# A recommender tower in steps of a quarter unit: one-sample pair products, and gathers that wait for a gram

**Profiler page.** One profiled execution on the slowest core, in us unless ns is written; L12 is line 12 of the kernel. 1 busy time (PEld: TensorE's weight loads), 2 busy tenths in 40 slices (PEclk: granted clock), 3 DMA queues, 4 the chain that ended last, 5 costly groups with the idle time before them and its releaser, 6 DMA issues.

```text
span 692.1 us, 9152 instructions
## 1 busy us (share of the span) xinstructions
PE 599.8 (87%) x3275; PEld 448.1 (65%) x3275; DVE 468.7 (68%) x680; ACT 308.9 (45%) x677; POOL 427.8 (62%) x420
## 2 busy tenths in 40 slices
PE   0447779888999899998999899998999899989777
PEld 0425656656777677876776677767686677656645
DVE  4266886958786768677777878676876877786100
ACT  1112454535455545545454554544454545454211
POOL 5777777777777777777777777777777720000000
PEclk9979999989999999999999999999999999999979
DMA  7811121111212121212112111212121200000000
GB/s 230 311 25 25 26 48 30 45 30 26 53 25 68 26 52 24 67 26 52 28 35 56 33 45 25 67 26 52 26 52 26 52 11 11 17 18 10 27 1 0
DMA packets 28540, 31.23 MB, mean 45 GB/s; under 512 B 9928, under 2 KB 20944, under 8 KB 28112
## 3 DMA queue, kind: packets, MB, share of 16 engines
q0 software_dynamic: 13312, 13.66, 10.1%
q1 hardware_dynamic: 15168, 16.99, 7.4%
q10 hardware_dynamic: 16, 0.01, 0.0%
HBM read 23.28 MB, written 0.01 MB: 34 GB/s over the span
## 4 chain that ended last, share of the span: by engine, by line
PE 57%; POOL 15%; DVE 12%; issue 9%; ACT 6%; DMA 1%; SPq 1%; ACTq 0%
POOL emb L248 15%; PE bank_z L367 11%; PE bank_m L402 11%; PE bank_h L379 10%; PE bank_y L353 7%; PE bank_u L342 5%; PE bank_t L327 5%; PE bank_m L410 4%; DVE tt L796 3%; DVE tt L813 2%; DVE ssum L803 2%; PE bank_t L319 2%; ACT sq L533 1%; PE bank_m L418 1%; ACT zbig L550 1%
## 5 line engine op out<-in xcount | busy, mean ns | idle before, releaser
L248 POOL DMA_INDIRECT emb<-in_tables,ids x416 | 427.6, 1028 | 130.3 <-issue 126.2
L367 PEld LDWEIGHTS bank_z<-tt 128*128 128x128 f32 x1024 | 136.1, 194 | 56.3 <-issue 32.6
L367 PE MATMUL bank_z<-tt 128*128 128x136 f32 x1024 | 161.4, 292 | 5.5 <-DVE tt L813 5.2
L550 ACT COPY zbig<-bank_z 128x408 f32<-128x408 f32 (+1 forms) x192 | 98.0, 511 | 137.6 <-PE bank_z L367 137.6
L803 DVE TENSOR_REDUCE ssum<-sq 128x32 f32<-128x1024 f32 x64 | 128.0, 2000 | 28.4 <-ACT sq L533 27.2
L796 DVE TENSOR_TENSOR tt<-bank_y,biasc 128x512 f32<-128x512 f32 x128 | 82.2, 684 | 86.0 <-PE bank_y L353 86.0
L379 PE MATMUL bank_h<-wz,zr 128*128 128x512 f32 x224 | 103.1, 601 | 3.9 <-ACT zr L557 3.9
L327 PEld LDWEIGHTS bank_t<-gram_w,embt 128*128 128x128 f32 x416 | 60.0, 209 | 43.2 <-ACT embt L518 31.1
L327 PE MATMUL bank_t<-gram_w,embt 128*128 128x128 f32 x416 | 65.8, 302 | 23.1 <-ACT embt L518 23.1
L342 PE MATMUL bank_u<-mix_w,emb 128*128 128x192 f32 (+4 forms) x512 | 81.8, 303 | 0.0
L813 DVE TENSOR_TENSOR tt<-tt,srs 128x1024 f32<-128x1024 f32 x64 | 78.4, 1225 | 2.2
(11 more groups left out here) (93 smaller groups left out, 494.0 us busy)
## 6 DMA issues: line engine op xcount, KB each, us to landing
emb<-in_tables,ids POOLq DMA_INDIRECT x416, 2.4
zs<-zbig SPq DMA_DIRECT2D x64, 70.0 KB
zs<-zbig SPq DMA_DIRECT2D x64, 42.0 KB
dense<-in_dense SPq DMA_DIRECT2D x8, 256.0 KB, 5.7
zbig<-in_wfull SPq DMA_DIRECT2D x1, 2048.0 KB, 10.8
wz<-in_wrows SPq DMA_DIRECT2D x1, 1792.0 KB, 14.4
w<-in_w SPq DMA_DIRECT2D x1, 1280.0 KB, 10.2
w<-in_w SPq DMA_DIRECT2D x1, 512.0 KB, 11.5
```

Source lines behind the costliest of these rows:

```text
L248: pool.indirect_dma_start(emb[:, e, t, D * a:D * a + D], None, x_in["tables"], bass.IndirectOffsetOnAxis(ap=ids[:, col:col + 1], axis=0),) ...
L367: mm = pe.matmul(bank_z[at % 2][:, o:o + 4 * ZC], quad[:, 4 * C0:4 * ZC], quad, start=True, stop=True)
L550: act.copy(zbig[:, u % 2, :, C0:CZ, g0:g0 + q1 - q0], bank_z[at % 2][:, 0:4 * ZC * (q1 - q0)].rearrange("p (g c j) -> p j c g", j=4, c=ZC) ...
```

**Starting point.**

| what | value |
|---|---|
| runs | 689.19, 692.35, 695.31 us |
| profiled execution | 694.04 us, of which the span is 692.1 us |
| mean granted TensorE clock | 0.968 |
| busy: TensorE | 599.8 us (87%) |
| busy: VectorE | 468.7 us (68%) |
| busy: GpSimd | 427.8 us (62%) |
| busy: ScalarE | 308.9 us (45%) |
| chain that ended last | PE 57%, POOL 15%, DVE 12%, issue 9%, ACT 6% |

**Reference program.**

```python
x = layer_norm(dense_t @ Wd.T, gd, bd)                               # 128 per sample
y = layer_norm(jnp.einsum('bnd,ed->bne', sparse_t, Ws), gs, bs)      # 26 rows, each 64 -> 128, normalised
y = jnp.einsum('bne,pn->bep', y, Wsi)                                # 26 rows -> 32 vectors
y = layer_norm(y, gsi, bsi)                                          # over the 32, for each of 128 places
T = jnp.concatenate([x[:, None, :], jnp.swapaxes(y, 1, 2)], axis=1)  # 33 vectors of 128
Z = jnp.einsum('bnd,bmd->bnm', T, T)                                 # all pair products of a sample
out = layer_norm(Z[:, TRIL_I, TRIL_J] @ Wl.T, gl, bl)                # 528 pairs -> 512, 384 kept
h = jnp.concatenate([out_384, r_dense_t], axis=1)
y = relu(relu(h @ W_top1 + b_top1) @ W_top2 + b_top2) @ W_top3
```

**Modification.**

- **Steps.** Every stage moves to another lag. A result of TensorE is read by ScalarE or VectorE in the step after (`CHAIN_AT`, `ZOUT_AT` and others stand one behind the stage that feeds them), and `GROUPS` cuts the 13 tiles 4, 3, 3, 3. The reduce, root and scale of `emb` run for each chunk, no longer in two parts of a unit.
- **Products.** `tt` holds each sample's 34 columns together. A matmul takes 32 columns of one sample as weights and its 34 as moving operand, and writes partitions 32j to 32j+31 of the one `bank_z`; the 32 samples of a chunk are 32 such matmuls in one piece. One copy of 272 columns takes them out, where there were three of 408, 408 and 272.
- **A bank for the gram.** `gram` writes `bank_g`, and the reciprocals `rstd` and `srs` are written into `bank_g` too. So `gram` waits for `scale_t` and `scale_e` of the same step.
- **Gathers** of a chunk wait also for the gram of the chunk four before it.
- **The end.** The last super-unit's `top1` is split: the dense part (`open_last`) into four banks that are free by then, and the rest (`close_last`) after.
- `wfull` has its own memory, and its preparation (`late`) stands a step or two later.

The core of the diff:

```diff
-GROUPS = ((0, 4), (4, 8), (8, 12), (12, 13))
-PARTS = ((0, 8), (8, 13))
-QUADS = ((0, 3), (3, 6), (6, 8))
+GROUPS = ((0, 4), (4, 7), (7, 10), (10, 13))
+PIECES = ((0, 3), (3, 5), (5, 7))
...
-A_AT, MIX_AT, PROJ_AT, PROD_AT = 0, 4, 5, 6
...
+TURN_AT, GRAM_AT, SCALE_AT, MIX_AT, PROJ_AT, CHAIN_AT, PROD_AT, ZOUT_AT = 2, 3, 4, 4, 5, 6, 7, 8
...
+OPEN_AT, CLOSE_AT = 8 * LAST + 17, 8 * LAST + 21
...
-        rstd = sb("rstd", [P, 2 * TILES])
         us = sb("us", [P, 2, 512])
-        tt = sb("tt", [P, 2, 32, ZC, 4])
-        sq = sb("sq", [P, 8, 4 * PR])
+        tt = sb("tt", [P, 2, UNIT, ZC])
+        sq = sb("sq", [P, 2 * GRP, PR])
         ssum = sb("ssum", [P, 2, 2 * GRP])
         sstd = sb("sstd", [P, 2, 2 * GRP])
-        srs = sb("srs", [P, 2, 2 * GRP])
-        zbig = sb("zbig", [P, 2, 4, CZ, 32])
-        wfull = zbig[:, 1].rearrange("p j c g -> p (j c g)")[:, 0:QS * MAXD].rearrange("p (s o) -> p s o", s=QS)
+        zbig = sb("zbig", [P, 2, CZ, 32])
+        wfull = sb("wfull", [P, QS, MAXD])
...
-        bank_t, bank_u = ps("bank_t"), ps("bank_u")
+        bank_t, bank_g, bank_u = ps("bank_t"), ps("bank_g"), ps("bank_u")
         bank_y = [ps("bank_y0"), ps("bank_y1")]
-        bank_z = [ps("bank_z0"), ps("bank_z1")]
+        bank_z = ps("bank_z")
         bank_h, bank_m = ps("bank_h"), ps("bank_m")
+        last_banks = (bank_t, bank_u, bank_y[0], bank_y[1])
 
...
                     after(pool, mixed, 4 * (u - EB) + min(c + 2, 4))
+                    after(pool, grammed, 4 * u + c - 3)
...
-                sp.wait_ge(zc_ok, 12 * u + 12)
+                sp.wait_ge(zc_ok, 4 * (u + 1))
                 sp.wait_ge(sumcol_ok, u + 1)
                 after(sp, zr_ok, u)
                 for j in range(4):
-                    sp.dma_start(zs[0:SPLIT, j], zbig[j:4 * LOW:4, b, j, 0:ROW_LO * SLOTS]
+                    low, high, end = PR * j, PR * j + LOW, PR * j + PR
+                    sp.dma_start(zs[0:SPLIT, j], zbig[low:high, b, 0:ROW_LO * SLOTS, :]
                                  ).then_inc(zs_in[b], 16)
...
-                after(pe, prod_ok, 4 * u + k)
+                after(pe, embt_ok, 4 * u + k)
...
+                after(pe, t_ok, 4 * u + k + GRAM_AT - CHAIN_AT + 1)
+                after(pe, scaled, 4 * u + k + GRAM_AT - SCALE_AT + 1)
...
-                pe.wait_ge(scaled, 2 * u + last + 1)
+                pe.wait_ge(scaled, 4 * u + h + 1)
...
-            def products(u, h, i):
-
-                if i == 0:
-                    pe.wait_ge(t_ok, 4 * u + h + 1)
-                    pe.wait_ge(xcol_ok, u + 1)
-                at = 12 * u + 3 * h + i
-                after(pe, zc_ok, at - 1)
-                q0, q1 = QUADS[i]
-                for q in range(q0, q1):
-                    o = 4 * ZC * (q - q0)
-                    quad = tt[:, u % 2, 8 * h + q, :, :].rearrange("p c j -> p (c j)")
-                    mm = pe.matmul(bank_z[at % 2][:, o:o + 4 * ZC], quad[:, 4 * C0:4 * ZC], quad,
-                                   start=True, stop=True)
+            def products(u, h):
+                pe.wait_ge(t_ok, 4 * u + h + 1)
+                pe.wait_ge(xcol_ok, u + 1)
+                after(pe, zc_ok, 4 * u + h)
+                for g in range(2 * GRP // 4):
+                    for j in range(4):
+                        one = tt[:, u % 2, 2 * GRP * h + 4 * g + j, :]
+                        mm = pe.matmul(bank_z[PR * j:PR * j + PR, ZC * g:ZC * g + ZC], one[:, C0:ZC], one,
+                                       start=True, stop=True)
                 mm.then_inc(z_done, 1)
...
+            def open_last():
+                pe.wait_ge(y_ok, 8 * NU)
+                pe.wait_ge(u_ok, 4 * NU)
+                pe.wait_ge(embt_ok, 4 * NU)
+                for c in range(4):
+                    for t in (3, 4):
+                        pe.matmul(last_banks[c][:, 0:SUP], w1[:, t, P * c:P * c + P],
+                                  dense[:, LAST % DB, t - 3, :], start=(t == 3), stop=False)
+
...
+            def close_last():
+                pe.wait_ge(zt_ok, NU)
+                for c in range(4):
+                    for t in range(3):
+                        mm = pe.matmul(last_banks[c][:, 0:SUP], w1[:, t, P * c:P * c + P], zt[:, t, :],
+                                       start=False, stop=(t == 2))
+                    mm.then_inc(last_done, 1)
...
+                if s == OPEN_AT:
+                    top2(LAST - 1)
+                    open_last()
...
+                if s == CLOSE_AT:
+                    close_last()
...
-            def products_out(u, h, i):
-
-                at = 12 * u + 3 * h + i
-                act.wait_ge(z_done, at + 1)
-                if h == 0 and i == 0:
+            def products_out(u, h):
+                act.wait_ge(z_done, 4 * u + h + 1)
+                if h == 0:
                     after(act, zs_in[u % 2], 8 * 16 * (u // 2))
-                if u == 1 and h == 0 and i == 0:
-                    act.wait_ge(late_v, 5)
-                q0, q1 = QUADS[i]
-                g0 = 8 * h + q0
-                act.copy(zbig[:, u % 2, :, C0:CZ, g0:g0 + q1 - q0],
-                         bank_z[at % 2][:, 0:4 * ZC * (q1 - q0)].rearrange("p (g c j) -> p j c g", j=4, c=ZC)
-                         ).then_inc(zc_ok, 1)
+                act.copy(zbig[:, u % 2, C0:CZ, 8 * h:8 * h + 8],
+                         bank_z[:, 0:8 * ZC].rearrange("p (g c) -> p c g", c=ZC)).then_inc(zc_ok, 1)
...
+                rstd = bank_g[:, 2 * GRP:2 * GRP + 2 * (t1 - t0)]
+                dve.reciprocal(rstd, std[:, 2 * t0:2 * t1]).then_inc(rstd_ok, 1)
+                dve.wait_ge(rstd_ok, 4 * u + k + 1)
                 rows = emb[:, u % EB, t0:t1, :].rearrange("p t (a d) -> p (t a) d", a=2)
...
-                dve.tensor_reduce(ssum[:, h % 2, :].rearrange("p (q j) -> p q j", j=4),
-                                  sq[:, :, :].rearrange("p q (v j) -> p q j v", j=4), AX.X, ALU.add
-                                  ).then_inc(ssum_ok, 1)
+                dve.tensor_reduce(ssum[:, h % 2, :], sq[:, :, :], AX.X, ALU.add).then_inc(ssum_ok, 1)
...
-                dve.reciprocal(srs[:, h % 2, :], sstd[:, h % 2, :]).then_inc(srs_ok, 1)
+                after(dve, prod_ok, min(4 * u + h + CHAIN_AT - SCALE_AT + 1, 4 * NU))
+                srs = bank_g[:, 0:2 * GRP]
+                dve.reciprocal(srs, sstd[:, h % 2, :]).then_inc(srs_ok, 1)
                 dve.wait_ge(srs_ok, 4 * u + h + 1)
-                y = tt[:, u % 2, 8 * h:8 * h + 8, C0:ZC, :]
-                by = srs[:, h % 2, :].rearrange("p (q j) -> p q j", j=4)
-                TT(y, y, by.unsqueeze(2).broadcast_to([P, 8, PR, 4]), ALU.mult).then_inc(t_ok, 1)
+                y = tt[:, u % 2, 2 * GRP * h:2 * GRP * h + 2 * GRP, C0:ZC]
+                TT(y, y, srs.unsqueeze(2).broadcast_to([P, 2 * GRP, PR]), ALU.mult).then_inc(t_ok, 1)
```

More of the change, by code:

```diff
@@ L454, in _ @@
             for s in range(STEPS):
[L455 to L483 removed]
+                c = chunk(s, PROD_AT)
+                if c:
+                    products(*c)
+                c = chunk(s, PROJ_AT)
+                if c:
+                    project(*c)
+                c = chunk(s, TURN_AT)
+                if c:
+                    turn(*c)
+                if s == OPEN_AT:
+                    top2(LAST - 1)
+                    open_last()
+                for piece in range(3):
+                    u = unit(s, FLAT_AT + piece)
+                    if u is not None:
+                        flat(u, piece)
+                    j = top1_of(s, piece)
+                    if j is not None:
+                        top1(j, piece)
+                if s == CLOSE_AT:
+                    close_last()
+                j = top3_of(s)
+                if j is not None:
+                    top3(j)
+                j = top2_of(s)
+                if j is not None and s != OPEN_AT:
+                    top2(j)
+                i = sup(s, DENSEX_AT)
+                if i is not None:
+                    dense_x(i)
+                i = sup(s, TURNX_AT)
+                if i is not None:
+                    turn_x(i)
+                i = sup(s, SUMX_AT)
+                if i is not None:
+                    sum_x(i)
                 u = unit(s, TURNZ_AT)
@@ new lines, in _ @@
+                u = unit(s, GAINZ_AT)
+                if u is not None:
+                    gains_z(u)
+                j = top1_of(s, 2)
+                if j is not None:
+                    relu1(j, 0)
+                j = top1_of(s - 1, 2)
+                if j is not None:
+                    relu1(j, 1)
+                if s == CLOSE_AT + 1:
+                    relu_last()
+                j = top2_of(s - 1)
+                if j is not None:
+                    relu2(j)
+                j = top3_of(s - 1)
@@ L637, in _ @@
+                if j is not None:
+                    store_y(j)
+                i = sup(s - 1, TURNX_AT)
+                if i is not None:
+                    gains_x(i)
```

(11 more changed lines are left out.)

310 lines of the change are left out of this document (129 added, 181 removed).

**Forecast.** TensorE was taken as the bound (72.2 of 75.9 us a round), GpSimd's gathers until step 20. Start 184 + steps 365 + tail 65 = 614 us of span, so 616, about 617 us; range 597 to 690, 8 in 10.

**After the run.** Faster: a run takes 11.2% less time than it did.

| | median | runs | profiled span |
|---|---|---|---|
| before | 691.85 us | 4 (689.19 to 695.31) | 692.1 us |
| changed | 614.88 us | 4 (613.36 to 616.21) | 613.6 us |

The ratio is 0.888, with a 95% interval of 0.884 to 0.893. The kernel is 77 us faster. The forecast was a time of 617 us.

The account below looks back on a forecast made before the run.

Parts of the forecast that it names:

- first turn of unit 5: End of the start stage, paced by GpSimd's gathers: predicted at 184 us, 10 less than before.
- 43 steps: Middle, from unit 5's first turn to the last turn: 8.5 us a step, 365 us where 405 were.
- Part 1, products: TensorE's 64 narrow product pairs a chunk partly overlap: 1.0 us a chunk, saving 1.05 us a step.
- Part 2, shapes: TensorE's changes of array shape: 0.20 us each, one entry more; a step without products takes 3.66 us.
- Part 3, waits: TensorE's products wait for ScalarE's copy out of `bank_z`, 0.3 us a step; gram's wait for `scale_t` and `scale_e` costs nothing.
- The loop through VectorE: Rival: gram's wait for `scale_t` of the same step makes a loop of 8.9 to 9.0 us; 640 us, 12%.
- Part 4, gathers: GpSimd's gathers start every 1.25 us instead of 1.33, with `srs` and `rstd` in PSUM; waiting for gram loses nothing.
- Part 5, the tail: From the last turn to the end: 31 us to the last products and 34 behind, 65 us for 93.5.
- One after the other: Rival: TensorE's product pairs run serially, 2.0 us a chunk, a step of 9.5; 659 us, with slower tail 662; 20%.
- Slower: Rival: loads and matmuls of narrow products don't overlap, 59 ns a pair, 3.7 us a chunk; 765 us, 13%.
- the last product of a chunk: Sign in the profile: a chunk's last product on `bank_z` starts under 1.3 us after its first.
- the bias that no longer waits: Sign in the profile: no waits of VectorE for `bank_y`.

Follow-up runs that it names:

- copy first: Changed kernel with ScalarE copying the products out of their bank ahead of the mixed result: 612.24 us, ratio 0.882 to the kernel before.

**Why the prediction was right.**

The forecast was 617 us and the time 614.88. It got faster by the mechanism foreseen, but the sum is better than its terms.

| term | predicted | measured |
|---|---|---|
| first turn of unit 5 | 184 | 180.8 |
| 43 steps | 365 (8.5 each) | 353.7 (8.23 each) |
| tail | 65 | 79.1 |

- **Part 1, products.** Right in kind, somewhat too dear. I predicted 1.0 us a chunk; in the middle, project's first matmul comes 0.82 us behind the first product on average, 0.68 at best. I placed the price by project, where two halves work at once, and four overlap more. This is 0.18 of the 0.27 us by which a step was shorter. The experiments on the order show that concurrency is the cause and that it is worth 43 us.
- **Part 2, shapes.** No run isolated the 0.20 us a change. The chain has a trace of it: the turn of four tiles, which now stands behind project, takes 0.59 us where it takes 0.44 in the earlier trace rows.
- **Part 3, waits.** I predicted 0.3 us a step for the copy; it is 10.5/43 = 0.24, and copy first removes it. The loop through VectorE did not appear. In the middle the gram waits for nothing of VectorE's, and the mix in front of it waits for `scale_e` five times, 1.5 us in all.
- **Part 4, gathers.** 1.25 us were predicted and 1.256 measured. The factors in SBUF brought 1.307 and cost 19 us, so the cause was right too. What I said beside it of the Trainium skill was read too quickly, as the last point shows. The 5 us that I added for setup work were too many; the turn came 3 us earlier. What the prediction missed is that the gathers are not only the floor of the start: 6.5 of them take 8.16 us against a step of 8.23, so they stand right behind TensorE all through the middle. With the gathers at this pace no step could fall below 8.16 us, and with copy first none did (8.19).
- **Part 5, the tail.** This is the step that failed, by 14 us. To the last products I was right (31 predicted, 30.1 measured). Behind them I predicted 34 and it took 49. In my words "the copy follows at once (0.5 for 5.9), DMAs 7.4, flat 7": the flat product would have begun some 8 us after the products, and it began 21.7 after. The DMAs and the copy to `zr` took 9.6 us for 7.4. The other 12 are the queue: I had followed the last unit's data and not TensorE's order, in which first layers, second layer and opening stand ahead of the flat product. Moving it forward and freeing the norm gave 8 us back. Norm and turn took 4.7 us for 3.3, behind ScalarE's queue, and the closing layers 8.34 us instead of 7, at a granted clock of 0.65.
- **Rivals.** One after the other: its price is real (1.89 us a chunk), its condition is not, since neighbours in the code go to different quarters. Slower: loads and matmuls would have needed 42 ns a pair, and even on one quarter they need 27. The rule of the Trainium skill (TensorE: Matmul & The Clock Gate, The mechanism) that loads overlap only where the row group differs does not describe these instructions; all use every row, and they follow each other at 9 ns.
- **Which gathers are held.** The Trainium skill (SBUF — State Buffer, Who interferes with whom) has a VectorE product of two SBUF operands contend with GpSimd's reads and infers that descriptor writing is spared. I took the 1.40 us gathers as speaking against that, and said that by it the gathers would stay at 1.33 us. The traces agree with it as far as they go: such a product holds up only some 0.1 us at the beginning of a gather (0.94 less 0.82), and the rest runs beside a product at full pace. An indirect gather takes its row numbers from `ids` in SBUF; whether it is this read that waits, no run shows.

Of the signs, the last product of a chunk, the bias that no longer waits and the gathers' median came as foretold; a round was 65.5 us and not 67 to 68, and the last turn came at 534.5 and not 549.

That the three stages add up to 613.6 us where 614 was predicted is luck: the tail's +14 met -11 in the middle and -3 at the start.

What the other edits are worth singly is not shown. Without the concurrency the change keeps 36 us. The two factors in PSUM are worth 19, measured with the concurrency in place. No run takes back the bank for the gram, the new lags or the split of the last first layer alone.

**What to carry to other kernels.**

When many narrow products fill one chunk, the order in the stream is part of the design: let neighbours go to different quarters of the columns; here the same instructions cost 43 us more in another order. Where GpSimd's gathers are near a bound, keep a small factor of a VectorE product in PSUM; here that was worth 19 us. When two resources need nearly the same time, an experiment on one of them shows little; relieve both before you call either free. And of a tail, read the queue of each engine, not the path of the last data: moving one operation forward paid only when the next engine's queue was cleared too.

**What the runs showed of the hardware.**

- Products with 32 columns of weights and 34 moving ones follow each other at 27 ns on one quarter of the columns, 15 ns on two and 9 ns on four, with their weight loads (64 of them in 1.89, 1.17 and 0.77 us).
- A gather that starts within a VectorE product with two operands in SBUF, with over 0.12 us of it left, ends 0.80 to 0.83 us behind the product's end (114 of 114 in two traces) and so takes up to 1.98 us instead of 0.94. One that starts up to 0.40 us before the product keeps 0.94 or 0.95 (52 of 52). VectorE's product gets no longer (1.23 us). With the factor in PSUM both keep their times (0.946 and 1.22 us).
- A stretch of 4.70 us in which TensorE worked 1.50 was followed by a granted clock of 0.65 over the next 8.34 us, so a part of them ran at 1.2 and a part at 2.4 GHz. Where TensorE had worked 9.49 of 9.49 us and then 1.33 of 1.95, the clock stayed at 1.00, and the same 24 instructions took 2.9 us less.
